# A two-layer token tower: 15 tile transposes leave TensorE for VectorE blocks and a trip through DRAM

**Profiler page.** The page is one execution under the profiler, slowest core; times in us unless marked ns, Lnnn a source line. Parts: engine busy times, 40 slices in busy tenths (PEclk is TensorE's granted clock), DMA queues, the critical chain, the costliest instruction groups (busy, mean ns, idle before and its releaser), DMA issues.

```text
span 585.1 us, 9509 instructions
## 1 busy us (share of the span) xinstructions
PE 578.7 (99%) x3666; PEld 521.1 (89%) x3666; DVE 409.5 (70%) x863; ACT 245.9 (42%) x432; POOL 159.3 (27%) x200
## 2 busy tenths in 40 slices
PE   9999999999999999999999999999999999999997
PEld 7888899998999899898998998998998998998986
DVE  3877677777777535877777777777777777777755
ACT  4655465554544431344244244244244244244333
POOL 6788876757753600100000000000000000000000
PEclk9999999999999999999999999999999999999999
DMA  6262212222110020001101101101101101101102
GB/s 191 82 226 83 81 55 64 73 64 73 55 54 19 20 72 20 18 20 40 51 19 41 51 18 39 53 19 44 47 19 44 48 19 45 46 1 38 37 1 75
DMA packets 16288, 30.17 MB, mean 52 GB/s; under 512 B 2801, under 2 KB 5489, under 8 KB 16241
## 3 DMA queue, kind: packets, MB, share of 16 engines
q1 hardware_dynamic: 11808, 20.35, 10.1%
q0 software_dynamic: 3072, 8.39, 4.9%
q10 hardware_dynamic: 1360, 0.79, 0.5%
HBM read 16.94 MB, written 12.58 MB: 50 GB/s over the span
## 4 chain that ended last, share of the span: by engine, by line
PE 95%; DVE 2%; ACT 1%; issue 0%; POOL 0%; DVEq 0%; ACTq 0%; POOLq 0%
PE up_ps L545 30%; PE st_ps L573 15%; PE up_ps L394 14%; PE st_ps L412 8%; PE xt_ps L357 7%; PE xt_ps L348 5%; PE st_ps L357 3%; PE xt_ps L423 3%; PE st_ps L423 3%; PE st_ps L365 2%; PE up_ps L501 1%; PE up_ps L365 1%; PE up_ps L442 1%; DVE xn L839 0%; POOL rstd L290 0%
## 5 line engine op out<-in xcount | busy, mean ns | idle before, releaser
L545 PE MATMUL up_ps<-xT,w_ff 128*128 128x512 f32 x768 | 193.2, 394 | 0.0
L545 PEld LDWEIGHTS up_ps<-xT,w_ff 128*128 128x128 f32 x768 | 137.8, 188 | 25.3
L774 ACT ACTIVATE work<-up_ps 128x512 f32<-128x512 f32 x96 | 57.7, 601 | 176.8 <-PE up_ps L545 176.8
L1006 DVE TENSOR_TENSOR work<-up_ps,work 128x512 f32<-128x512 f32 x96 | 66.2, 690 | 75.8 <-ACT work L774 74.5
L288 POOL TENSOR_SCALAR var_eps<-mv 128x4 f32<-128x4 f32 x32 | 7.5, 233 | 350.8 <-DVE mv L815 350.7
L573 PEld LDWEIGHTS st_ps<-w_ff,hT 128*128 128x128 f32 x752 | 96.7, 188 | 4.2
L573 PE MATMUL st_ps<-w_ff,hT 128*128 128x256 f32 x752 | 98.8, 281 | 0.0
L394 PE MATMUL up_ps<-xT,w 128*128 128x512 f32 x336 | 84.2, 399 | 0.0
L394 PEld LDWEIGHTS up_ps<-xT,w 128*128 128x128 f32 x336 | 61.3, 188 | 12.8
L280 POOL DMA_INDIRECT hres<-table,idx x64 | 65.7, 1026 | 19.3 <-issue 17.4
L999 DVE TENSOR_TENSOR hT<-work,hT 128x512 fp32r<-128x512 f32 x96 | 65.7, 684 | 2.1 <-ACT hT L781 0.6
(11 more groups left out here) (96 smaller groups left out, 620.4 us busy)
## 6 DMA issues: line engine op xcount, KB each, us to landing
out<-hres SPq DMA_DIRECT2D x15, 512.0 KB, 2.8
bv_dram<-bv SPq DMA_DIRECT2D x16, 256.0 KB, 2.0
s_in<-bv_dram SPq DMA_DIRECT2D x16, 256.0 KB, 2.6
hres<-table,idx POOLq DMA_INDIRECT x64, 2.8
hres<-w_gate SPq DMA_DIRECT2D x1, 768.0 KB, 4.8
hres<-w_up SPq DMA_DIRECT2D x1, 768.0 KB, 7.2
hres<-w_down SPq DMA_DIRECT2D x1, 768.0 KB, 9.1
out<-hres SPq DMA_DIRECT2D x2, 256.0 KB, 2.0
```

Of the source, the lines that this page charges most:

```text
L545: mm = pe.matmul(up_ps[:, 2 * (m % 2) + side, :], w_gu[:, ws, k, c:c + P], xT[:, rs, k, :], start=n == 0, stop=n == KD * len(parts) - 1)
L774: act.activation(silu[:, m % 2, :], up_ps[:, 2 * (m % 2), :], ACT.Silu, scale=SCALE).then_inc(silu_set, 1)
L1006: dve.tensor_tensor(hid[:, m % 2, :], up_ps[:, 2 * (m % 2) + 1, :], silu[:, m % 2, :], ALU.mult).then_inc(hid_set, 1)
```

**Starting point.**

- median time, 3 runs: 586.91 us
- time of the profiled execution: 586.87 us
- its span: 585.1 us
- busy: PE, PE weight loads: 578.7 us (99%), 521.1 us (89%)
- busy: DVE, ACT, POOL: 409.5 us (70%), 245.9 us (42%), 159.3 us (27%)
- share of the chain that ended last: PE, DVE, ACT: 95%, 2%, 1%
- of it, transposes (L348): 5% (both layers)
- DMA: 30.17 MB, mean 52 GB/s
- granted TensorE clock: 9 tenths or more in all 40 slices

**Reference program.**

```python
h = take(W.T, x)                                  # (16, 512, 256) float32
# layer 1: gated recurrence
n = layernorm(h)
u = gelu(n @ W_u.T + b_u) * sigmoid(n @ W_g.T + b_g)
s_t = s_{t-1} @ A.T + (u_t @ Bm.T);   y_t = s_t @ Cm.T + D
h = h + y
# layer 2: feed-forward, 256 -> 768 -> 256, integer weights times 1/127
n = layernorm(h)
h = h + (silu(n @ wg.T) * (n @ wu.T)) @ wd.T
```

**Modification.** Tile 16, the first of the second layer, is still transposed by TensorE. For tiles 17 to 31, VectorE transposes the 32x32 blocks of `xn` into `xb` in one instruction of 128x1024; four transfers of 128 KB write `xb` to DRAM in pieces of 512 bytes, one transfer of 512 KB brings it back as `xw` with the blocks in their places, and ScalarE and VectorE read `xw` in SBUF where they read `xt_ps` in PSUM. Normalization and block transposition now stand ahead of `add_down(j - 1)` in VectorE's order. The first `down` of a tile waits for the halves of `add_down` one by one. On SP the store of tile j-1's output stands between the store of the blocks and the load. `xn` holds its groups in another order. `xb` and `xw` lie in what was `raw`, used in the first phase.

```diff
+        xb = raw[:, 0:2].rearrange("p n k d -> p (n k d)").rearrange("p (n c) -> p n c", c=P)
+        xw = raw[:, 2:4].rearrange("p n k d -> p (n k d)").rearrange("p (k c) -> p k c", k=KD)
+        x_dram = nc.dram_tensor("x_dram", (KD * BLOCKS, SQ, BLOCKS, P), F32, kind="Internal").ap()
...
+            def store_blocks(n):
+                sp.wait_ge(xb_set, moved_to(n))
+                if moved_to(n) > 1:
+                    sp.wait_ge(xw_loaded, 16 * (moved_to(n) - 1))
+                for a in range(BLOCKS):
+                    sp.dma_start(x_dram[:, :, a, :].rearrange("n j x -> j n x"),
+                                 xb[a * SQ:(a + 1) * SQ, :, :]).then_inc(xb_stored, 16)
+            def load_whole(n):
+                sp.wait_ge(xb_stored, 16 * BLOCKS * moved_to(n))
+                if not on_pe(n - 1):
+                    sp.wait_ge(xlo_set, 2 * n)
+                sp.dma_start(xw[:, :, :], x_dram.rearrange("(k b) j a x -> (b j) k (a x)", k=KD)).then_inc(xw_loaded, 16)
...
-            for j in range(LAST):
+            for j in range(TILES):
+                if j < LAST:
+                    store_blocks(TILES + j + 1)
+                if j > 0:
+                    store(j - 1)
+                if j < LAST:
+                    load_whole(TILES + j + 1)
                 if j + BV_AHEAD < TILES:
                     load_next(j + BV_AHEAD)
-                store(j)
...
                 def down(j, m):
                     pe.wait_ge(hlo_set, KH * j + m + 1)
-                    if m == 0:
-                        if j > 0:
-                            pe.wait_ge(out_set, 2 * j)
-                        else:
-                            pe.wait_ge(yt_added, 4)
+                    if m == 0 and j == 0:
+                        pe.wait_ge(yt_added, 4)
                     for r in range(GROUPS):
+                        if m == 0 and j > 0 and r % 2 == 0:
+                            pe.wait_ge(out_set, 2 * j - 1 + r // 2)
...
                     gate_up(j, 4)
-                    if j < LAST:
-                        if j + 2 < TILES:
-                            pe.wait_ge(p_set, j + 3)
-                        else:
-                            pe.wait_ge(yt_added, 2 * j + 4)
-                        transposes(TILES + j + 1)
                     gate_up(j, 5)
...
+            def to_blocks(n):
+                dve.wait_ge(xn_set, n + 1)
+                if moved_to(n) > 1:
+                    dve.wait_ge(xb_stored, 16 * BLOCKS * (moved_to(n) - 1))
+                dve.transpose(xb[:, :, :].rearrange("p n (r i) -> p r n i", i=SQ),
+                              xn[:, :, :].rearrange("p r (n j) -> p r n j", j=SQ)).then_inc(xb_set, 1)
...
                 for m in range(1, KH - 1):
                     hid_mul(j, m)
                     hid_lo(j, m - 1)
+                    if m == 1 and j < LAST:
+                        norm_apply(TILES + j + 1)
+                        to_blocks(TILES + j + 1)
                     if m == 1 and j > 0:
                         add_down(j - 1)
-                    if m == 2 and j < LAST:
-                        if j + 2 < TILES:
-                            true_sum(j + 2, xt_ps[:, 0, :])
-                        norm_apply(TILES + j + 1)
+                    if m == 2 and j + 2 < TILES:
+                        true_sum(j + 2, xt_ps[:, 0, :])
```

More of the change, by code:

```diff
@@ L47 @@
 FIRST_PIECE = 3
+SQ = 32
+BLOCKS = P // SQ
 SHARED_TILES = 9
@@ L127, in build @@
         warm_set = sem("warm_set")
+        xb_set = sem("xb_set")
+        xb_stored = sem("xb_stored")
+        xw_loaded = sem("xw_loaded")
         bv_stored = [sem("bv_stored0"), sem("bv_stored1")]
@@ L211, in x_of, with on_pe, moved_to, x_rows @@
             return xT_early if n in (1, 3) else xT
+        def on_pe(n):
+            return n <= TILES
+        def moved_to(n):
+            return n - TILES
+        def x_rows(n, k):
+            if on_pe(n):
+                return xt_ps[:, k, :].rearrange("p (r a i) -> p r a i", a=BLOCKS, i=SQ)
+            return xw[:, k, :].rearrange("p (a r i) -> p r a i", a=BLOCKS, i=SQ)
+        def x_part(n, part, k):
+            return x_of(n)[:, part, k, :].rearrange("p (r a i) -> p r a i", a=BLOCKS, i=SQ)
         def state(i):
@@ L347, in transposes @@
                             c = s * STATES + g * P
-                            t = pe.transpose(xt_ps[:, k, c:c + P], xn[:, 2 * g + s, k * P:(k + 1) * P], ident[:, :])
+                            t = pe.transpose(xt_ps[:, k, c:c + P], xn[:, 2 * s + g, k * P:(k + 1) * P], ident[:, :])
                     t.then_inc(xt_done, 1)
@@ L665, in x_hi @@
                 for k in range(KD):
-                    act.wait_ge(xt_done, 2 * n + k + 1)
-                    act.activation(x_of(n)[:, HI, k, :], xt_ps[:, k, :], ACT.Copy).then_inc(xhi_set, 1)
+                    if on_pe(n):
+                        act.wait_ge(xt_done, 2 * n + k + 1)
+                    else:
+                        act.wait_ge(xw_loaded, 16 * moved_to(n))
+                    act.activation(x_part(n, HI, k), x_rows(n, k), ACT.Copy).then_inc(xhi_set, 1)
             def gates(i, m):
@@ L836, in norm_apply @@
                 if n > 0:
-                    dve.wait_ge(xt_done, 2 * n)
+                    if on_pe(n - 1):
+                        dve.wait_ge(xt_done, 2 * n)
+                    else:
+                        dve.wait_ge(xb_set, moved_to(n - 1))
                 for r in range(GROUPS):
-                    last = dve.tensor_scalar(xn[:, r, :], hres[:, (n % TILES) * GROUPS + r, :],
+                    g, s = divmod(r, 2)
+                    last = dve.tensor_scalar(xn[:, 2 * s + g, :], hres[:, (n % TILES) * GROUPS + r, :],
                                              mv[:, slot, r, 0:1], rstd[:, slot, r:r + 1], ALU.subtract, ALU.mult)
                 last.then_inc(xn_set, 1)
+            def to_blocks(n):
[4 more added lines that the diff above has]
+                              xn[:, :, :].rearrange("p r (n j) -> p r n j", j=SQ)).then_inc(xb_set, 1)
             def x_lo(n):
@@ L845, in x_lo @@
                     dve.wait_ge(xhi_set, 2 * n + k + 1)
-                    dve.tensor_tensor(x_of(n)[:, LO, k, :], xt_ps[:, k, :], x_of(n)[:, HI, k, :].bitcast(F32),
+                    dve.tensor_tensor(x_part(n, LO, k), x_rows(n, k), x_part(n, HI, k).bitcast(F32),
                                       ALU.subtract).then_inc(xlo_set, 1)
```

**Forecast.** TensorE was taken to set the time, without a gap in the second layer: 586.9 us less 15 x 0.87 = 13.1 us gives 573.9, plus 0.8 us allowed for losses, 574.7 us, range 573.0 to 580.5.

**Effect.** The kernel now needs 2.0% more time.

The changed kernel takes 598.40 us, median of 4 runs (597.73 to 601.16), beside 586.66 us for the kernel before: ratio 1.0201, 95% interval 1.0186 to 1.0216. It was forecast at 574.7 us, faster, with a range of 573.0 to 580.5.

A forecast was written before the change was run, and what follows sets the result against it.

The forecast's parts named there:

- what TensorE is relieved of: Second layer, TensorE's chain: 15 groups of eight transposes at 0.87 us go, a gross gain of 13.1 us, 586.9 to 573.9.
- 0.8 us allowed for stalls: All tiles together: a few tenths lost in some, most likely the first and the last; 0.8 us in all.
- VectorE has room: VectorE's order: normalization (1.38 us) and block transposition come ahead of the additions, and the first down product just fits.
- the block transposition at 1.4 us: VectorE, 128x1024: estimated at 1.4 us, as 128x512 operations take about 0.64 to 0.69 us.
- the additions just ahead of the first down product: Shown tile: first addition done at 467.6, both at 468.2, first down product at 468.35.
- the round trip of 6.2 us: Transfers of x through DRAM: store 1.2 + 2.2 us and load 2.8 us, plus some contention with the output store.
- a budget of 7.7 us: From blocks ready at 466.9 until x must be back by 474.6, before the next tile's first gate product at 475.84.
- the contention that the prediction named but didn't price: Round trip: "some contention" with the output store standing between block stores and load, given no size of its own.
- The prediction's 1.2 us: Block stores: the 1.2 in "Store 1.2 + 2.2", added to the packets' 2.2 us without a stated source.
- Their price, 34 ns each: Block stores: packets of about 580 bytes take some 34 ns, so 1024 of 512 bytes are 2.2 us over 16 engines.
- Its own rival: Round trip over 9 us (or slow block transposition) stalls every tile by some 1.3 us, near 594 us; slower 0.09.

**Why the prediction was wrong.**

**The main cause.** x comes back from DRAM too late in every one of the 15 tiles, and TensorE waits for it at the start of the next. When the load was given other data and issued at the start of the tile, with every instruction and every byte kept, the kernel took 574.95 us instead of 598.40, and TensorE waited for x nowhere.

**Right: what TensorE is relieved of.** The prediction took 15 x 0.87 = 13.1 us off and landed, with 0.8 us allowed for stalls, on 574.7 us. With x in time the kernel took 574.95 us, 12.2 us under the 587.13 of the kernel before in the same comparison; a tile was 21.03 us instead of 21.92.

**Right: VectorE has room.** The prediction put the block transposition at 1.4 us, from a 128x512 operation, and the additions just ahead of the first down product. The transposition of 128x1024 float32 took 1.25 us, and the only wait of TensorE for an addition in the changed kernel was 0.6 us, once. The Trainium skill, "Vector Engine (DVE) Microarchitecture Reference", section "The reshape front-end and per-opcode configuration", says of the block transposition that it sustains an element per cycle and lane; the trace agrees with a rate no worse than that of the elementwise operations (0.68 us for 512 columns). That the down product waits by halves is worth nothing in the kernel before: put alone into it, it gave 587.13 us against 586.84. In the changed kernel, where the additions end later, it wasn't taken out.

**Wrong: the round trip of 6.2 us.** This is the step that failed. The prediction added 1.2 + 2.2 us for the stores and 2.8 us for the load, against a budget of 7.7 us. The round trip measured 7.9 to 9.2 us over the 15 tiles. The second column is a tile of the run in which the output store was moved behind the load, with no other large transfer beside it; the third and fourth are the tiles of the changed kernel (the first of them has no output store, the load's 4.2 us are from it; one with an instruction packet lost nothing and is left out):

| us | predicted | by themselves | beside the output store | with an instruction packet too |
|---|---|---|---|---|
| stores, from the block transposition to landing | 3.4 | 3.9 | 4.4 to 4.5 | 5.2 to 5.3 (4 tiles) |
| load | 2.8 | 3.5 | 3.5 to 3.8 | 4.2 to 4.85 (5 tiles) |
| sum | 6.2 | 7.4 | 7.9 to 8.3 | 8.1 to 9.2 |

The budget was nearly right. With x in time, the stores could be issued from 457.68 and the next tile began at 466.66, 8.98 us later; copy, subtraction and their handovers take 1.6 of them (465.29 to 466.87 in the tile shown), for which the prediction had 1.2. That leaves 7.4 us, just what the round trip takes by itself. So two terms were mis-sized, the stores by 1.0 to 1.9 us and the load by 0.7 to 2.0, and the contention that the prediction named but didn't price decides between in time and late.

- **The issue.** SP starts the last of the four stores 1.40 us after the block transposition, and the round trip can't end before it. The prediction's 1.2 us comes from no row and isn't explained; if it was meant for the issue, it was nearly right. With two of the four issued by ScalarE the kernel took 590.54 us, 7.9 us less.
- **The packets.** Their price, 34 ns each, held: in the tile of the second column 1,088 packets took about 35 ns each (56.5% of 16 engines' 4.2 us). What the sum of packet times leaves out is the time before the first and behind the last of them: from the start of the last issue to landing it is 2.5 us at best, against 2.2 for the packets. Stored in pieces of 4 KB in place of 512 bytes, the blocks landed sooner and the kernel took 592.24 us, 6.2 us less.
- **The load.** It was priced by the output store, 2.8 us for the same size, which moves in the other direction and had nothing beside it in the kernel before (SP's next transfer is issued 8.3 us later). No load of 512 KB landed in under 3.4 us in any run.
- **The output store.** Beside the block stores it lengthens them from 2.5 to 3.0 us behind the last issue. With it moved behind the load the kernel took 592.54 us, 5.9 us less. Issued just behind the load instead, it stretched the load to 4.1 us, and the kernel took 602.15 us.
- **Packets on the instruction queue,** which the prediction didn't have. In ten of the 15 tiles one packet of 0.02 MB on that queue falls into the stores or the load. In nine of these the stores take 3.8 to 3.9 us behind the last issue in place of 3.0, or the load 4.2 to 4.85 in place of 3.5 to 3.8; in one nothing is lost. TensorE waited 14.3 us for the x of those ten tiles (2.25 of them in the first, where only 7.4 us of its work, in place of 9.0, stand behind the block transposition), and 3.6 us for that of the five others. In the runs with the output store moved and with the stores in 4 KB pieces it is the same: stores of 3.5 us or more have such a packet in their window. These are coincidences in time in the traces; no run moved these packets.

Each of the three changes that helped (two issuing engines, larger pieces, the output store moved) makes up a quarter to a third of the 23.5 us that lateness costs, and none alone is enough. A part of each gain is the clock, which fell in no tile or one in their profiled runs, in place of two. They were not tried together. Removing only the wait of the load for the stores didn't suffice either: the kernel took 587.59 us, and TensorE still waited for x 14 times, because the load then shared the engines with the stores and took 5.3 us.

**Wrong: what a late x costs.** The prediction allowed 0.8 us of stalls in all, since it saw the sum inside the budget by 1.5 us, with contention named but given no number. Its own rival, a round trip of over 9 us and 594 us, was the right mechanism with too high a threshold: only one tile took over 9 us, and all 15 were late. Over the 15 changed tiles of the profiled run, from the first gate product of the first tile (240.98) to that of the last (576.78), 335.8 us passed. Before it was 322.6 us (240.37 to 562.94), so 309.5 without the transposes. The loss is 26.3 us:

- 17.9 us are TensorE's waits for x, 1.2 us a tile.
- About 4.9 us are in the first product group behind each wait: 2.17 us instead of 1.84 in the chain, 15 times. TensorE's work in a tile is 21.35 us so, and 21.03 us where x came in time.
- 3.0 us are the clock. In two of the tiles TensorE's work took 22.8 us instead of 21.35. After a wait of 2.25 us the granted clock stood at 0.50, that is 1.2 instead of 2.4 GHz, from 259.8 to 263; the row of this tile has 0.93 on average. In the other tile TensorE waited 1.81 us, worked 1.6 us at full clock, and then stood at 0.50 from 331.4 to 334.8. The first of the two:

```profile
258.00:259.80 1.80, 0.00 (x0) 0.02 (x1) 0.83 (x2) 1.49 (x3) 0.00 (x0) 0.98 0.11 41
259.80:261.00 1.20, 1.19 (x3) 1.01 (x4) 1.20 (x3) 0.76 (x3) 0.00 (x0) 0.50 0.00 0
```

That is 25.8 us; with TensorE's one wait of 0.6 us for an addition it is all of the 26.3, within rounding. Of these 13.05 eat the gain, and the rest is the 13.2 us by which the tiles grew. The profiled run is the longest of the four, with two such clock drops; the others have a higher mean clock (0.997 for 0.994), and the median lies 11.7 us over the kernel before.

**Still open.** What would happen without the instruction packets in the way wasn't tried, and why one tile with such a packet lost nothing isn't known. Whether the three changes that each helped would together bring x in time is open too.

**What to carry to other kernels.**

A path through DRAM has to be summed from its first issue to the last engine that reads the result, hop by hop, with the issue time of each transfer, with the transfers that share the DMA engines, and from rows of the same direction and packet size; then it must stand against the time the bounding engine really leaves. A margin of 1.5 us out of 7.7 on borrowed numbers was none, and the shortfall is paid in every tile. Look at all queues in the window of a transfer that is late, those of the instructions too. To find what a late operand costs, keep all the work and all the bytes but feed the consumer data that is there in time: here that one run separated 23.5 us of lateness from the work itself.

**What was unexpected on the hardware.**

A transfer of 512 KB issued beside 1 MB of others took 5.3 us instead of 3.5, so taking away a semaphore wait in front of it gained only 1 us of the round trip. A single packet of 0.02 MB on the instruction queue, about 0.96 us on one of 16 DMA engines, goes with a later landing of the transfer that it falls into, by 0.8 to 0.9 us for the stores and 0.4 to 1.3 us for the load, in nine of ten tiles; no run moved such a packet. A short gap costs TensorE more than its length: about 0.33 us in the products behind it each time. And in two of the 15 tiles the granted clock was at half for over 3 us, right behind a wait of 2.25 us, and 1.6 us behind one of 1.81 us.
